# A decoder layer on eight cores: context load, causal product and first gates reordered

## The diff under test

The context load is issued right behind the keys, without waiting for the queries, and its two products and the energy product move ahead. The warm-ups go from 10 to 7. The causal step matrices are kept in 64 rows, one product per head instead of two of 32 rows. The loads of the up and down weights wait until all maxima have been added. The second transpose of the maxima comes ahead of the joint stage, and VectorE adds them one head earlier. The first four gate blocks are begun with the first half of `u_tr` (e = 0, the first 128 features of the tokens), ahead of the second output projection, and ended with the other (e = 1).

```diff
-WARM_UP = 10
+WARM_UP = 7
...
+            load(context[:], context_in, "context")
             sp.wait_ge(loaded["queries"], 16)
-            load(context[:], context_in, "context")
...
             load(wg_sb[:], wgT, "wg")
+            sp.wait_ge(m_added, QUADS)
             load(wu_sb[:], wuT, "wu")
...
-            def causal_steps(head, part):
+            def causal_steps(head, rows):
                 r = head % 4
-                return add(t_bank[:, r].rearrange("p (s k) -> p s k", s=4)[:, 0:4:2], key_steps[tile(r), part],
-                           query_steps[tile(r), part].unsqueeze(1).to_broadcast([TILE, 2, P]), stop=(part == 1))
+                return add(t_bank[:, r].rearrange("p (s k) -> p s k", s=4)[:, 0:4:2], key_steps[rows],
+                           query_steps[rows].unsqueeze(1).to_broadcast([HALF, 2, P]), stop=True)
...
-                for part in range(2):
-                    causal_steps(c, part)
-                    mm = causal_steps(c + 1, part)
-                mm.then_inc(st_ready, 1)
+                causal_steps(c, slice(0, HALF))
+                causal_steps(c + 1, slice(HALF, P)).then_inc(st_ready, 1)
...
+            def hidden_part(w, bank, f, e):
+                return add(bank[:, blk(f % 4)], w[:, e, blk(f)], u_tr[:, e], start=(f % 4 == 0 and e == 0), stop=(e == EB - 1))
...
             project_keys(0)
-            scores(0)
             project_context(0)
             project_context(1)
+            scores(0)
+            energy()
             project_queries(1)
             project_keys(1)
-            energy()
             scores(1)
             maxima_transposed(0)
             project_values(0)
             project_values(1)
+            maxima_transposed(1)
             both(4, 0, 1)
-            maxima_transposed(1)
...
             heads_mixed(1)
+            pe.wait_ge(loaded["wg"], 16)
+            pe.wait_ge(uT0_out, 1)
+            for f in range(4):
+                hidden_part(wg_sb, gate_banks[0], f, 0)
             output_projection(1)
-            pe.wait_ge(uT0_out, 1)
-            pe.wait_ge(uT1_out, 1)
-            pe.wait_ge(loaded["wg"], 16)
-            hidden(wg_sb, gate_banks[0], range(2))
             tokens_mixed()
-            hidden(wg_sb, gate_banks[0], range(2, 4)).then_inc(gate_ready, 1)
+            for f in range(4):
+                mm = hidden_part(wg_sb, gate_banks[0], f, 1)
+            mm.then_inc(gate_ready, 1)
...
-            for head in range(6, 9):
-                score_max(head)
+            score_max(6)
+            score_max(7)
             add_maxima(1)
+            score_max(8)
```

More of the change, by code:

```diff
@@ L73, in decoder_layer @@
         wd_sb = sb("wd_sb", [P, FB, E])
-        steps = sb("steps", [P, 4, P], BF16)
+        steps = sb("steps", [P, 2, P], BF16)
         ident, ones = sb("ident", [P, P]), sb("ones", [P, P])
@@ L175, in decoder_layer @@
         scale_bank = s_bank[:, 3]
-        key_steps, query_steps = steps[:, 0:2], steps[:, 2:4]
+        key_steps, query_steps = steps[:, 0], steps[:, 1]
         x_own = [x_tr[:, e].rearrange("p (a t) -> p a t", a=TB)[:, :, 0:HALF] for e in range(EB)]
@@ L518, in transposed @@
                 for head in heads:
[L519 to L523, removed]
+                    if head % 2 == 0:
+                        causal_steps(head, slice(0, HALF))
+                    else:
+                        causal_steps(head, slice(HALF, P)).then_inc(st_ready, 1)
             def maxima_transposed(quad):
@@ L612, in hidden @@
                     for e in range(EB):
-                        mm = add(bank[:, blk(f % 4)], w[:, e, blk(f)], u_tr[:, e], start=(f % 4 == 0 and e == 0), stop=(e == EB - 1))
+                        mm = hidden_part(w, bank, f, e)
                 return mm
@@ L883, in causal @@
         later = np.tile(np.where(i[None, :] < i[:, None] + 1, MASKED, 0.0), (1, 2))
-        steps = [np.tile(a[TILE * n:TILE * n + TILE], (4, 1)) for a in (key, later) for n in range(2)]
+        steps = [np.tile(a, (2, 1)) for a in (key, later)]
         return bf16_bits(np.concatenate([np.zeros((P, P)), unseen], 1)), bf16_bits(np.concatenate(steps, 1))
```

## The program it belongs to

```python
# x (4,256,256), context (4,256,128); 16 heads, each a pair of softmax maps of depth 8
q, k, v = x @ Wq.T * 8**-0.5, x @ Wk.T, x @ Wv.T
a = softmax(q @ k.T + causal)              # 32 maps of 256 x 256 per sequence
a = a[:, :, 0] - lam * a[:, :, 1]
o = rmsnorm(a @ v) * g * (1 - LAMBDA_INIT)
x = layernorm(x + o @ Wo.T)
energy = (context @ Xq.T + bq) @ (context @ Xk.T + bk).T
x = layernorm(x + x_mixed_by(softmax(energy)))
x = layernorm(x + (silu(x @ Wg.T) * (x @ Wu.T)) @ Wd.T)    # hidden 1024
```

## Baseline

| | |
|---|---|
| time, median of 3 runs | 52.89 us (52.39 to 53.02) |
| profiled execution: time, span of the slowest core | 52.99 us, 51.2 us |
| PE busy | 42.5 us (83%) |
| DVE busy | 27.7 us (54%) |
| POOL busy | 20.9 us (41%) |
| ACT busy | 16.1 us (31%) |
| chain that ended last | PE 63%, DMA 16%, DVE 6%, ACT 5%, issue 3% |
| of it, waiting for the load of the context | 8% |

### Profiler output for the unedited kernel

One profiled execution on the slowest core, in us unless ns is written; L12 is line 12 of the kernel. 1 busy time (PEld: TensorE's weight loads), 2 busy tenths in 40 slices (PEclk: granted clock), 3 DMA queues, 4 the chain that ended last, 5 costly groups with the idle time before them and its releaser, 6 DMA issues.

```text
span 51.2 us, 1116 instructions; the slowest of 8 cores (49.1 to 51.2 us)
## 1 busy us (share of the span) xinstructions
PE 42.5 (83%) x402; PEld 31.6 (62%) x402; DVE 27.7 (54%) x126; ACT 16.1 (31%) x36; POOL 20.9 (41%) x37
## 2 busy tenths in 40 slices
PE   4999944999999598898996999979999999995000
PEld 2334731985875566674563498847999999882000
DVE  0001580974897889916388498206462699703230
ACT  4703120171019565969029131722000290000000
POOL 3971065039999794049408707700024000000500
PEclk9999999999999999999999999999999999999975
DMA  0381399218979899995100000000000000000002
GB/s 0 55 324 49 64 269 359 76 21 216 347 186 331 282 301 301 320 397 250 51 0 0 0 0 0 0 0 0 13 0 0 0 0 0 0 0 0 0 4 98
DMA packets 1876, 5.52 MB, mean 108 GB/s; under 512 B 208, under 2 KB 720, under 8 KB 1488
## 3 DMA queue, kind: packets, MB, share of 16 engines
q1 hardware_dynamic: 1872, 5.46, 34.6%
HBM read 5.33 MB, written 0.13 MB: 107 GB/s over the span
## 4 chain that ended last, share of the span: by engine, by line
PE 63%; DMA 16%; DVE 6%; ACT 5%; issue 3%; POOLq 1%; POOL 0%
PE t_bank L382 38%; PE s_bank L382 21%; DMA context<-context_in 8%; DMA queries<-queries_in 7%; ACT prob L322 5%; PE s_bank L555 2%; DVE masked L714 2%; POOLq L46 1%; DVE x L856 1%; DVE stats L853 1%; DVE q_m L723 1%; PE s_bank L534 1%; PE t_bank L534 1%; ACT o_tr L344 1%; DVE maxima L714 1%
## 5 line engine op out<-in xcount | busy, mean ns | idle before, releaser
L714 DVE CUSTOM_DVE_ANT_0 masked<-s_bank,context 128x128 bf16<-128x128 f32 (+1 forms) x32 | 9.5, 354 | 2.2 <-DMA context<-context_in 1.3
L322 ACT ACTIVATE prob<-t_bank 128x768 f32<-128x768 f32 x8 | 6.2, 810 | 4.5 <-PE t_bank L382 4.5
L382 PE MATMUL s_bank<-k_m,q_m 32*128 32x128 f32 (+1 forms) x64 | 5.5, 344 | 1.6 <-DVE k_m L703 0.7
L223 POOL TENSOR_SCALAR q_m<-q_raw,keys 128x128 f32<-128x128 f32 x6 | 4.7, 785 | 4.4 <-ACT q_raw L290 4.4
L233 POOL TENSOR_TENSOR rms<-ss,half_power 128x4 f32<-128x4 f32 x4 | 4.1, 1018 | 4.1 <-DVE ss L749 4.1
L382 PE MATMUL t_bank<-q_m,k_m 32*128 32x256 f32 (+1 forms) x64 | 5.4, 347 | 0.2 <-ACT prob L322 0.2
L382 PEld LDWEIGHTS s_bank<-k_m,q_m 32*128 32x128 f32 x64 | 3.2, 185 | 3.2 <-issue 1.1
L627 PE MATMUL s_bank<-const-bfloat16-1.0 128*128 128x512 bf16 x10 | 4.4, 625 | 0.8 <-PEq L927 0.8
L382 PEld LDWEIGHTS t_bank<-q_m,k_m 32*128 32x128 f32 x64 | 4.2, 184 | 0.7 <-DVE q_m L723 0.4
L382 PE MATMUL s_bank<-prob,v_sb 128*32 128x256 f32 (+1 forms) x64 | 3.8, 333 | 0.7 <-ACT prob L322 0.4
L279 POOL TENSOR_TENSOR var<-mv,eps 128x1 f32<-128x1 f32 x1 | 0.2, 189 | 8.6 <-DVE mv L854 8.6
(11 more groups left out here) (115 smaller groups left out, 84.2 us busy)
## 6 DMA issues: line engine op xcount, KB each, us to landing
wg_sb<-wgT SPq DMA_DIRECT2D x1, 1024.0 KB, 8.4
wu_sb<-wuT SPq DMA_DIRECT2D x1, 1024.0 KB, 12.7
wd_sb<-wdT SPq DMA_DIRECT2D x1, 1024.0 KB, 14.6
queries<-queries_in SPq DMA_DIRECT2D x1, 384.0 KB, 3.7
context<-context_in SPq DMA_DIRECT2D x1, 320.0 KB, 4.3
second<-second_in SPq DMA_DIRECT2D x1, 256.0 KB, 4.6
values<-values_in SPq DMA_DIRECT2D x1, 256.0 KB, 4.8
wo_by_out<-woN SPq DMA_DIRECT2D x1, 256.0 KB, 4.0
```

The lines of the kernel that those rows point to most:

```text
L223: nc.gpsimd.tensor_scalar(q_m[:, half, j, :, m], q_raw[:, half].rearrange("p (a t) -> p a t", a=TB), low, high, ALU.max, ALU.min).then_inc ...
L322: nc.scalar.activation(prob[:, quad, heads], t_bank[:, heads, 0:SEEN], ACT.Exp, scale=SCALING).then_inc(exp_done, 1)
L382: return nc.tensor.matmul(out_ap, lhsT, rhs, start=start, stop=stop, skip_group_check=True)
L714: ins = nc.vector.tensor_tensor_reduce(masked[:, r, cols], s_bank[:, r, cols], mask, 1.0, LOWEST, ALU.add, ALU.max, maxima[:, quad, late, ...
```

## On the chip

Slower: a run takes 2.1% more time than it did.

The changed kernel took 53.88 us (median of 4 runs, 53.62 to 54.08) against 52.89 us for the kernel before (median of 3): ratio 1.021, 95% interval 1.011 to 1.030. It is slower by about 1.0 us, where 1.0 us less was forecast.

The account below looks back on a forecast made before the run. The prediction took the front to be bound by the context load. From 52.9 us it subtracted 0.9 us gained by 20 us and 0.1 us for the single causal product, giving 51.9 us, range 51.0 to 53.0 us.

Parts of the forecast that it names:

- Fewer warm-ups let the first product start 0.3 us earlier: Front of TensorE: three warm-ups fewer end that row near 3.9 us; the first product then waits only for its load.
- the strongest way to the other side: Front: later queries and keys, slow first projections and a row-scale wait end near 53.6 us; slower by over 2% got 0.08.
- the 1.0 us for the slow pace: First projections: seven warm-ups with idle time behind them leave these at the warm-ups' slower pace, costing 1.0 us or more.
- the 0.5 us for queries and keys that land later: Front loads: queries and keys share their transfer with the context and so land 0.5 us later.
- the 0.3 us of a row-scale wait: Last part of the unfavourable case: a wait for the row scale adds 0.3 us, ending near 53.6 us.
- The context lands 3 us earlier and leaves the chain: Front: without its gate the context load lands about 3 us earlier, beside the keys, and no longer bounds the kernel.
- The context product pushes the scores back 0.3 us: Front of TensorE: the 1.13 us product fills the 0.73 us wait for masked keys and delays the scores about 0.3 us.
- Energy and second scores come earlier: Behind the first maxima: the energy product and second scores were expected about 1.3 us earlier.
- The second transpose ahead of the joint stage costs 0.4 us and saves 0.32: Joint stage: the earlier transpose gives back some 0.4 us but removes VectorE's 0.32 us wait behind it.
- the single causal product gives 0.1 us: Step products: halving 32 short products gains 0.1 us, as most of the saving hides behind exponentials.
- The last weights land in time: Up and down weights: although held back, they are needed only after 39 us and arrive by then; no term in the sum.
- The split gates cost nothing: Gates: they follow the output projection without idle time, so beginning them on a token half fills nothing: 0 us.

## Afterwards

### Why the prediction was wrong

**The main cause is the cut from ten warm-ups to seven, in the new order of the front.** The changed kernel took 53.88 us, 1.021 times the kernel before. With ten warm-ups and everything else as changed it took 52.72 to 53.19 us, 1.004 times, and the two intervals don't meet. TensorE starts at its lower level: the warm-ups, 512 columns each, start 0.43 us apart, which is 1.2 GHz. The profile's granted clock reads 1.00 over all of this and doesn't show the level; the length of like rows does. The keys' product takes 1.03 us at 2.4 GHz and 1.91 at 1.2. With ten warm-ups (five traces, 40 cores) it took at most 1.45 us; with seven (three traces, 24 cores) over 1.5 us on 11 cores. On the slowest core of the changed kernel the queries, keys and context products all ran slow, 1.23, 1.91 and 1.91 us, the first scores began at 8.99 us, and VectorE's first maximum came at 10.45 us, where 9.12 was the latest of the kernel before and 9.57 the latest with ten warm-ups.

By what one trace shows, the new order is part of the cause. Seven warm-ups in the kernel before did not delay the first maximum on any core of their one trace (7.36 to 8.91 us), though the keys' product was slow on three: it started earlier, and behind it came a 0.73 us wait before the next products. In the new order the context product comes directly behind the keys' product and ran at the slow pace too, in 1.68 to 1.91 us instead of 1.13, on 4 of 16 cores of the two traces with seven warm-ups.

The Trainium skill (TensorE: Matmul & The Clock Gate, "What's actually happening") says that the clock starts throttled, that activity releases it, and that the moment of release varies from run to run. The traces agree that the start is slow and its end varies, and they show that it varies between the cores of one execution: in the changed kernel the keys' product took 1.03 us on one core and 1.91 on two, and the first of these cores ended at 49.9 us, the others at 51.7 and 52.1.

Point by point:

- *Fewer warm-ups let the first product start 0.3 us earlier; the sum has no term for a slow pace, which is only the risk.* This is the step that failed. The start did move, by 0.56 us, but the pace was lost. The prediction named the slow pace as the strongest way to the other side, at 53.6 us, and left that outside its range of 51.0 to 53.0 us without a reason; the time is that of the slowest of eight cores, each with its own moment at which the pace rises. That 53.6 lies close to the 53.88 measured is partly luck: of its terms, the 1.0 us for the slow pace nearly came about (first maximum at 10.45 us, and 9.57 with ten warm-ups), the 0.5 us for queries and keys that land later did not (3.6 us after issue, 3.7 before), and in place of the 0.3 us of a row-scale wait the gates cost 0.39 us, mostly by a wait for `u_tr`.
- *The context lands 3 us earlier and leaves the chain.* It did leave the chain of the slowest core. It landed at 6.62 us there, 2.2 us earlier than 8.79, taking 5.0 us instead of 4.3 from issue to landing. On four other cores of the changed kernel TensorE still waited 0.29 to 0.65 us for it. The keys landed 5.3 us after their issue on one core with ten warm-ups and 4.9 us on one with seven and the gates put back; the kernel before and its two variants, which load the context later, show at most 3.8 us on 24 cores.
- *The context product pushes the scores back 0.3 us, the first maximum comes at 8.1 us.* Even with ten warm-ups it came at 8.75 to 9.57 us, against 7.51 to 9.12 in the kernel before: the scores start 1.06 us behind the context product, and where that product waits for its load the 0.73 us wait for the masked keys no longer covers it. With the scores ahead again the maximum came at 7.64 to 8.98 us, the energy came later, and the time was the same (ratios 1.006 and 1.004). VectorE's first maximum alone doesn't set the pace.
- *Energy and second scores come earlier.* Right in kind: from the first maximum to the product of the values 3.60 us instead of 4.29.
- *The second transpose ahead of the joint stage costs 0.4 us and saves 0.32; the single causal product gives 0.1 us.* From the product of the values to the copy of the cross map the slowest core took 8.34 us instead of 8.17. With the next stretch that is 0.28 us lost up to the first product with `v_sb` (10.05 us instead of 9.77, within 0.01 on every core). TensorE's wait moved and did not go away: 0.62 us for the maxima before the transpose, where it had waited 0.61 us for the queries behind it. The step products' busy time fell from 2.4 us to 1.9. The two were not tried apart, so what each gave or cost stays open.
- *The last weights land in time, and holding them changes nothing.* They did land in time (by 36.2 us on the slowest core, first used at 40.5). The second half is wrong, in the change's favour: in the kernel before, the first value products took 2.13 to 2.14 us on two cores, the slowest among them, and 1.87 us on two more, instead of 1.51, and these cores took up to 11.49 us from there to the last head mix instead of 10.86. With only these loads held, all eight cores took the short time and the runs came at 52.20 to 52.64 us instead of 52.25 to 54.32. This is why the changed kernel with ten warm-ups, whose front up to the product of the values gains nothing (13.17 us, 13.21 before) and which loses 0.28 us behind it and 0.39 at the gates, comes out level with the kernel before.
- *The split gates cost nothing.* They cost 0.39 us on every core, from the last head mix to the first up product (5.52 us instead of 5.13). The prediction saw no idle time between the output projection and the gates, and so missed that the projection covered the copy of `u_tr`; ahead of it the gates meet 0.24 us of new wait, and the scale product comes a little later. With the gates back the stretch was 5.13 to 5.14 us again, at ten and at seven warm-ups.

The forecast was 0.9 us gained at the front and 0.1 behind; measured on the slowest core were 0.84 lost up to the product of the values (1.53 - 0.69), 0.28 lost to the value products, 0.62 regained there and 0.39 lost at the gates.

Open: how the streaming weights slow the value products. On the slowest core before, 295 GB/s moved from 22 to 24.5 us, but a core with 321 GB/s there took the short 1.51 us, and another took 1.87 us while only 70 GB/s moved. Open too is why seven warm-ups in the kernel before scatter up to 54.84 us: its trace shows longer value products on seven of eight cores, and the longest executions were not traced.

### What to carry to other kernels

Warm-ups that look like idle filler are paid for in the pace of what follows: compare the length of like products across all cores, not the granted clock of the slowest, before taking any away. With eight cores the time is the worst of eight draws: with seven warm-ups in the new order the first maximum came at 10.0 us or later on 5 of 16 traced cores, and 12 of 14 executions took 53.2 us or more (all four of the changed kernel, eight of ten with the gates put back; none of eight with ten warm-ups). Before a product is moved out of a gap, look at what that product was covering: a row without idle time in front may owe that to its neighbour.

### What the runs showed of the hardware that was not expected

- The pace of TensorE rises at another moment on each core of one execution: in the changed kernel, where all cores ran the same seven warm-ups, it was full by the keys' product on one core (5.13 us) and not yet when the first scores began on another (8.99 us, 1.27 us instead of 0.94).
- In the old order seven warm-ups did no harm at the front of the one traced execution: the first maximum came at 7.36 to 8.91 us, as the slow products started up to 1.0 us earlier and were over before the scores.
- Where the last weights were not held back, 32 like value products took 1.59 to 2.68 us on 11 of 16 cores, three of them with a wait of 0.24 to 0.56 us for issue in their middle; with those loads held back they took 1.51 us on all 48.
- The early context load of the changed kernel took 4.2 to 5.4 us to land beside queries and keys, against 3.0 to 4.5 us behind them in the kernel before.
